# The tail of a quantized FFN kernel: one integer product moved ahead of the last product, and VectorE's last operations in another order

### What does this kernel compute?

```python
y = x @ W_base.T + b_base + lora(x, cond)          # 512 -> 512, fp32
lhs_scale = max(abs(y), axis=2) / 127              # one per token
q_lhs = clip(round(y / lhs_scale), -127, 127)
acc = q_lhs @ q_rhs                                # integer product
out = x + acc * lhs_scale * rhs_scale
```

### Which lines change?

Tile 59's integer product stands ahead of product 63 instead of after it, and its dequantization and residual add move into the last step of the last pair. Tile 63's transposes on TensorE come after tile 62's integer product instead of before it. VectorE dequantizes tiles 61, 62 and both halves of 63, then adds the two halves of 63, then tile 62; the stores of these follow in the same order.

```diff
 # stores
-            sp.wait_ge(last_out_set, 1)
-            sp.dma_start(last_rows[:, 2], out_sb[:, 1, 2]).then_inc(last_stored[2], 16)
             for h in range(2):
                 cols = slice(h * N // 2, (h + 1) * N // 2)
-                sp.wait_ge(last_out_set, h + 2)
+                sp.wait_ge(last_out_set, h + 1)
                 sp.dma_start(last_rows[:, 3, cols], out_sb[:, 1, 3, cols]).then_inc(last_stored[3 + h], 16)
+            sp.wait_ge(last_out_set, 3)
+            sp.dma_start(last_rows[:, 2], out_sb[:, 1, 2]).then_inc(last_stored[2], 16)
...
 # TensorE
-                            if not (last and n == PT - 2):
-                                int8_product(j - LAG + 1, b - 1, t + 1)
+                            int8_product(j - LAG + 1, b - 1, t + 1)
...
-            int8_product(TILES - 5, B - 2, NT - 1)
             int8_product(TILES - 4, B - 1, 0)
...
             last_int8_product(1, w_ps[0])
-            last_transposes(1, NT - 1)
             pe.wait_ge(last_q_t_set, 1)
             last_int8_product(2, w_ps[1])
+            last_transposes(1, NT - 1)
...
 # VectorE
+                        if last and n == PT - 1:
+                            dequantize(TILES - 5, 3)
...
-            dequantize(TILES - 5, 3)
             dequantize(TILES - 4, 4)
-            last_dequantize(z_last[:, 0], w_ps[0], 1, TILES - 2)
+            dve.wait_ge(out_set, TILES - 4)
+            last_dequantize(z[:, 1], w_ps[0], 1, TILES - 2)
             dve.wait_ge(x_in[1], 16 * PAIRS)
-            dve.wait_ge(stored[2], 16 * (PAIRS - 1))
             dve.wait_ge(stored[3], 16 * (PAIRS - 1))
-            last_dequantize(z_last[:, 1], w_ps[1], 2, TILES - 1)
-            dve.wait_ge(z_set, TILES - 1)
-            nc.vector.tensor_tensor(out_sb[:, 1, 2], z_last[:, 1], x_res[:, 1, 2], ALU.add).then_inc(last_out_set, 1)
-            dve.wait_ge(out_set, TILES - 4)
+            last_dequantize(z_last[:, 0], w_ps[1], 2, TILES - 1)
             for h in range(2):
                 cols = slice(h * N // 2, (h + 1) * N // 2)
-                last_dequantize(z[:, 1, cols], (y_ps[0], t_ps[0])[h], 3, TILES + h, cols)
+                last_dequantize(z_last[:, 1, cols], (y_ps[0], t_ps[0])[h], 3, TILES + h, cols)
+            for h in range(2):
+                cols = slice(h * N // 2, (h + 1) * N // 2)
                 dve.wait_ge(z_set, TILES + h)
-                nc.vector.tensor_tensor(out_sb[:, 1, 3, cols], z[:, 1, cols], x_res[:, 1, 3, cols], ALU.add
+                nc.vector.tensor_tensor(out_sb[:, 1, 3, cols], z_last[:, 1, cols], x_res[:, 1, 3, cols], ALU.add
                                         ).then_inc(last_out_set, 1)
+            nc.vector.tensor_tensor(out_sb[:, 1, 2], z_last[:, 0], x_res[:, 1, 2], ALU.add).then_inc(last_out_set, 1)
...
 # GpSimd
+                        if last and n == PT - 1:
+                            add_residual(TILES - 5, PAIRS - 1, 0, 3)
...
-            add_residual(TILES - 5, PAIRS - 1, 0, 3)
             add_residual(TILES - 4, PAIRS - 1, 1, 0)
-            add_residual(TILES - 3, PAIRS - 1, 1, 1, z_last[:, 0])
+            add_residual(TILES - 3, PAIRS - 1, 1, 1)
```

More of the change, by code:

```diff
@@ L634, in tokens_lo, with add_residual @@
                                         ALU.subtract).then_inc(xt_lo_set, 1)
-            def add_residual(j, i, s, t, z_from=None):
+            def add_residual(j, i, s, t):
                 if t == 0:
@@ L641, in add_residual @@
                 wait(pool, z_set, j + 1)
-                nc.gpsimd.tensor_tensor(out_sb[:, s, t], z[:, t % 2] if z_from is None else z_from, x_res[:, s, t],
-                                        ALU.add).then_inc(out_set, 1)
+                nc.gpsimd.tensor_tensor(out_sb[:, s, t], z[:, t % 2], x_res[:, s, t], ALU.add).then_inc(out_set, 1)
             nc.gpsimd.memset(ones[:], 1.0).then_inc(ones_set, 1)
```

### What does the profiler show before the change?

The page is one execution under the profiler, slowest core; times in us unless marked ns, Lnnn a source line. Parts: engine busy times, 40 slices in busy tenths (PEclk is TensorE's granted clock), DMA queues, the critical chain, the costliest instruction groups (busy, mean ns, idle before and its releaser), DMA issues.

```text
span 298.4 us, 4447 instructions
## 1 busy us (share of the span) xinstructions
PE 286.1 (96%) x1230; PEld 204.5 (69%) x1246; DVE 250.6 (84%) x480; ACT 158.3 (53%) x274; POOL 180.8 (61%) x149
## 2 busy tenths in 40 slices
PE   6989999999999999999999999999999999999991
PEld 2457577777777777777777777777777777777750
DVE  1698899889889888988989889898888888888675
ACT  3428565565556456655655565466546545554330
POOL 2434558566665866576576757656675765666343
PEclk9999999999999999999999999999999999999999
DMA  6995152675959657494966759495765849446485
GB/s 162 354 415 178 38 176 73 209 231 148 312 127 260 226 195 221 155 297 134 261 214 220 202 197 278 113 290 177 246 197 192 261 123 322 138 123 209 86 270 211
DMA packets 47081, 61.47 MB, mean 206 GB/s; under 512 B 35168, under 2 KB 37472, under 8 KB 43104
## 3 DMA queue, kind: packets, MB, share of 16 engines
q1 hardware_dynamic: 47072, 61.36, 67.2%
HBM read 36.45 MB, written 16.78 MB: 178 GB/s over the span
## 4 chain that ended last, share of the span: by engine, by line
PE 76%; DVE 15%; issue 3%; DMA 3%; ACT 1%; DVEq 0%; SPq 0%
PE z_ps L304 16%; PE y_ps L281 15%; PE y_ps L284 15%; PE y_ps L278 15%; PE w_ps L251 4%; PE w_ps L253 4%; PE w_ps L252 4%; DVE y_max L517 3%; DVE y_ps L515 3%; PE w_ps L244 2%; DMA q_t<-q_int 2%; DVE z L530 2%; DMA b_raw<-lora_b_dram 2%; DVE w_ps L505 1%; DVE w_lo L509 1%
## 5 line engine op out<-in xcount | busy, mean ns | idle before, releaser
L633 POOL TENSOR_TENSOR xt_lo<-xt,xt_hi 128x512 fp32r<-128x512 f32 x60 | 77.3, 1290 | 88.2 <-ACT xt_hi L407 84.1
L412 ACT ACTIVATE q<-y_ps,y_inv 128x512 f32<-128x512 f32 x64 | 44.1, 689 | 106.9 <-DVE y_inv L523 106.9
L278 PE MATMUL y_ps<-w_hi,xt_hi 128*128 128x512 f32 x252 | 98.6, 391 | 0.0
L281 PE MATMUL y_ps<-w_lo,xt_hi 128*128 128x512 f32 x252 | 98.5, 391 | 0.0
L284 PE MATMUL y_ps<-w_hi,xt_lo 128*128 128x512 f32 x252 | 98.4, 390 | 0.0
L642 POOL TENSOR_TENSOR out_sb<-z,x_res 128x512 f32<-128x512 f32 x61 | 78.5, 1288 | 8.8 <-DVE z L530 8.8
L515 DVE TENSOR_TENSOR y_ps<-y_ps,bias_all 128x512 f32<-128x512 f32 x64 | 44.4, 694 | 18.3 <-PE y_ps L284 18.3
L304 PE MATMUL z_ps<-f_q,q_t 128*128 128x512 bf16 x228 | 54.6, 380 | 1.3 <-DVE z L530 0.2
L278 PEld LDWEIGHTS y_ps<-w_hi,xt_hi 128*128 128x128 f32 x252 | 47.3, 188 | 10.9 <-ACT q L412 0.2
L281 PEld LDWEIGHTS y_ps<-w_lo,xt_hi 128*128 128x128 f32 x252 | 47.3, 188 | 10.8 <-DVE w_lo L509 0.3
L284 PEld LDWEIGHTS y_ps<-w_hi,xt_lo 128*128 128x128 f32 x252 | 47.3, 188 | 10.2 <-POOL xt_lo L633 0.3
(11 more groups left out here) (58 smaller groups left out, 157.4 us busy)
## 6 DMA issues: line engine op xcount, KB each, us to landing
x_res<-x_in_dram SPq DMA_DIRECT2D x16, 1024.0 KB, 6.5
xt<-x_t_dram SPq DMA_DIRECT2D x15, 1024.0 KB, 5.2
out_dram<-out_sb SPq DMA_DIRECT2D x30, 512.0 KB, 3.4
w_base<-w_base_t_dram SPq DMA_DIRECT2D x4, 256.0 KB, 5.5
xt<-x_t_dram SPq DMA_DIRECT2D x4, 256.0 KB, 6.4
f_raw<-ffn_w_t_dram SPq DMA_DIRECT2D x4, 256.0 KB, 6.7
q_t<-q_int SPq DMA_TRANSPOSE x62, 2.6
out_dram<-out_sb SPq DMA_DIRECT2D x3, 256.0 KB, 2.6
```

What stands on the lines that cost most here:

```text
L278: nc.tensor.matmul(ps[:], hi, w_hi[:, s, k], start=(k == 0), stop=False)
L281: nc.tensor.matmul(ps[:], hi, w_lo[:, s, k], start=False, stop=False)
L412: nc.scalar.activation(q[:, t % 2], y_ps[t % 2][:], ACT.Copy, bias=MAGIC + Q_OFF, scale=y_inv[:, n:n + 1]).then_inc(q_set, 1)
L633: nc.gpsimd.tensor_tensor(xt_lo[:, s, k], xt[:, s, k], xt_hi[:, s, k].bitcast(fp32), ALU.subtract).then_inc(xt_lo_set, 1)
```

### What were the times without the change?

| What | Before |
| --- | --- |
| time, median of 3 runs (lowest to highest) | 298.39 us (298.29 to 299.07) |
| the profiled execution's own time | 300.1 us |
| span in that execution's profile | 298.4 us |
| TensorE busy (matmuls) | 286.1 us, 96% |
| VectorE busy | 250.6 us, 84% |
| GpSimd busy | 180.8 us, 61% |
| ScalarE busy | 158.3 us, 53% |

### What was expected?

The prediction took TensorE's last product, then a serial VectorE chain, as the bound. VectorE's gain of 0.4 us less about 0.2 us for the larger last store left 0.2 us: 298.2 us, between 297.6 and 298.7.

### Did it help?

Run time stayed within half a per cent, down by 0.29%.

The changed kernel takes 297.71 us (median of 22 runs, 297.18 to 299.81), the kernel before 298.61 us beside it (22 runs, 297.88 to 300.83). The ratio is 0.9971 with a 95% interval of 0.9957 to 0.9985: a gain of 0.87 us, 0.45 to 1.28 us.

The account below looks back on a forecast made before the run.

Parts of the forecast that it names:

- the sum: Whole forecast: VectorE's gain of 0.4 us less about 0.2 us for the larger last store, a gain of 0.2 us.
- the contention on VectorE would go: VectorE's tail: GpSimd done near 293.2 us, before any VectorE add; tile 62's add takes 0.75 us instead of 1.67 us.
- The slower way that was feared: GpSimd's last add still overlaps tile 62's, again 1.67 us; end 0.9 us later, about 299.1 us; slower by over 0.3%: chance 0.05.
- product 63 would be 0.88 us later: TensorE's tail: tile 59's integer product moved ahead delays product 63, its row maxima and quantization by 0.88 us.
- product 61 would not move: TensorE's tail: tile 61's product still waits for its DMA transposition landing at 289.26 us, with only tile 60's product before it.
- tile 63's integer product: TensorE's tail: transposes after product 62 make it start near 292.15 us instead of 291.27 us, 0.88 us later.
- VectorE would end 0.4 us earlier: VectorE's tail: last dequantization ends near 293.75 us, then two half adds and one whole add: 295.35 us against 295.73 us.
- the forecast end (11.80 us): VectorE's forecast end, 295.35 us in the span, counted here from the start of tile 62's bias add.
- the larger last store would give back 0.2 us: End of kernel: the last store of 256 KB lands in 2.6 us, one of 128 KB in 2.4 us.

### Why the direction was right and the size was not

In this part the kernel before has two profiles: the first, shown ahead of the change, and a second of the same program. "After the bias add" counts from the start of tile 62's bias add on VectorE, which lies ahead of all that was changed.

The median of 297.71 us lay in the forecast range of 297.6 to 298.7 us, but only 0.11 us above its lower end, and the sum behind it had a gain of 0.2 us where 0.45 to 1.28 us was measured. That the range held is owed to its width, not to the sum.

The main cause of the gain of 0.87 us: VectorE's last adds, which read two SBUF tensors, no longer run beside GpSimd's adds. Before, the two engines met at tile 62's and tile 61's adds, and one held the other: in one profile VectorE's add of tile 62 took 1.67 us, in another of the same kernel GpSimd's add of tile 61 took 1.77 instead of 1.26 us and then held VectorE's next half add to 0.97 instead of 0.42 us. After the change GpSimd is done 0.04 us before VectorE's first add, and every add takes its undisturbed time. With GpSimd's add of tile 61, and its store's wait for it, left out of the kernel before, the time fell by 1.17 us (ratio 0.9961, 0.9941 to 0.9982); no run parts the held adds from the store that waits for them. Operations that read one of their two tensors from PSUM were not disturbed: a half dequantization beside GpSimd's add took 0.48 us, and 0.47 us alone. The Trainium skill (SBUF — State Buffer, section "Who interferes with whom") states that a VectorE instruction with two SBUF inputs contends with a GpSimd instruction that reads SBUF, and that the issue order decides who blocks; the traces agree, with both orders seen, 1.67 us for the loser in one and 1.77 us in the other.

Neither half of the change is shown to do it alone. VectorE's new order alone gave a ratio of 0.9984 (0.9960 to 1.0007), with a first half add still waiting for GpSimd; the earlier product of tile 59 with TensorE's new order gave 1.0009 (0.9989 to 1.0028), the two engines still meeting. The first moves VectorE's adds to a later time, the second lets GpSimd start its last two adds earlier, so that with both it is done 9.64 us after the bias add, against 9.91 us with VectorE's order alone.

Point by point:

- That the contention on VectorE would go, because GpSimd's last add would end before VectorE's first: it did, but with 0.04 us between them, not the 0.55 us that was forecast. The slower way that was feared, another overlap with GpSimd's last add, was close and did not come.
- That product 63 would be 0.88 us later: its bias add moved from 3.65 to 4.49 us after tile 62's, 0.84 us.
- That product 61 would not move, because the DMA transposition lands at the same time: it began at 5.39 us after the bias add, against 5.76 and 5.58 us in the two profiles of before. The transposition landed late in those; without the wait TensorE is ready at 5.4 us, in the old order too (5.41 us in two runs that kept it). It landed 3.9 us after issue in the changed kernel and 5.2 and 5.0 us before; no run shows whether the change did that, or what it is worth. So tile 63's integer product began 0.47 us later than in the first profile (0.65 us than in the second), not 0.88 us.
- That VectorE would end 0.4 us earlier: after the bias add it ended 1.14 us earlier than in the first profile, 0.53 us than in the second. Of the 0.76 us between the forecast end (11.80 us) and the measured one (11.04 us), 0.44 us are the earlier tile 63 and 0.31 us the adds, which follow each other more closely than their single durations: 1.28 us from the last dequantization's end, not 0.42 + 0.42 + 0.75 = 1.59 us.
- That the larger last store would give back 0.2 us, by 256 KB against 128 KB: this is the term that failed. Size alone does not set it. With a 128 KB store last in the changed kernel the last two stores landed 3.2 and 2.9 us after issue; with tile 63's stores left out the 256 KB landed in 2.4 us. Stores that stood apart differed by 0.3 us (2.4 us for 256 KB, 2.1 us for 128 KB); what counts for more is how closely the last stores follow each other. Before, in the second profile, GpSimd's held add delayed tile 61's store and the ones behind it, so that the last store was issued 0.23 us after VectorE's end and took 3.1 us to land; in the changed kernel it is issued 0.02 us after and takes 2.8 us. Against that profile the stores added to the gain instead of taking from it: of some 0.9 us at the end of the span, 0.53 us are VectorE's end, 0.21 us the issue, and the rest lies between issue and end. Against the first profile, whose stores stood apart, they took 0.8 of VectorE's 1.14 us.

The step behind the last two points: the sum took one execution's tail for the kernel's. In that execution, which took 300.1 us, a transposition that let product 61 begin only at 5.76 us gave GpSimd the first turn, which cost VectorE most but spread the stores, and its tail (14.85 us) was 0.54 us shorter than in the other profile of the same kernel (15.39 us). Measured against the first tail the change would be worth 0.32 us, near the forecast 0.2 us; the measured 0.87 us is near what the second gives, some 0.9 us. How often each course occurs was not measured, so that the split of the gain between VectorE and the stores rests on one pair of profiles.

### What carries over to other kernels?

When GpSimd and VectorE both add from SBUF near the end, look at the start times of both: keep VectorE on operations that read PSUM until GpSimd is done, and only then let it add. A gain read from a race within 0.2 us should be read from more than one execution. At the end of a kernel, count the stores that leave in the last two microseconds together: here their queue made more of the end of the span than the size of the last one.

### What did the runs show of the hardware that was not expected?

- Who waited changed with starts a tenth of a microsecond or so apart: with VectorE 0.04 us ahead (twice seen) GpSimd's add took 1.77 us, with GpSimd 0.13 us ahead VectorE's add took 1.67 us.
- The execution whose VectorE work ended later (12.18 against 11.57 us) ended its span earlier (14.85 against 15.39 us), because its stores were spread out.
- The issue of a store took 0.33 us when stores stood apart, and 0.35 to 0.46 us when they followed closely.
- The transposition of tile 61 landed 3.6 to 3.9 us after issue in the four profiles with the earlier product of tile 59, and 4.4 to 5.2 us in the four without it. No run tested why.
